# A graph layer in one launch: how many experts' weights are in flight, and how a 53-column unit's features are loaded

**Profile.** How to read it: one execution, slowest core, us unless ns; L and a number is a source line. 1 busy time by engine, 2 the same in 40 slices (tenths; PEclk the granted TensorE clock), 3 DMA queues, 4 the chain that set the end, 5 groups by cost and what they waited for, 6 DMA issues and landing times. The chain is left out here.

```text
span 1553.3 us, 28645 instructions
## 1 busy us (share of the span) xinstructions
PE 1422.2 (92%) x8206; PEld 877.4 (56%) x8207; DVE 1041.3 (67%) x2289; ACT 700.5 (45%) x1482; POOL 588.0 (38%) x641
## 2 busy tenths in 40 slices
PE   7999996999999999999969999999997288999986
PEld 3444433333333333333348887878886177999973
DVE  6988892566666666666648888888884533555538
ACT  4666662344444444444426555564653122232335
POOL 3311134777777777777600111111111112333320
PEclk8999996999999999999979999999998689999999
DMA  3434337888888888887767766767651297222226
GB/s 110 127 95 117 97 100 276 303 253 266 269 249 268 254 264 267 254 270 247 226 142 186 176 177 169 185 160 186 167 133 51 87 344 268 70 74 69 75 90 207
DMA packets 162510, 284.61 MB, mean 183 GB/s; under 512 B 30876, under 2 KB 110080, under 8 KB 162425
## 3 DMA queue, kind: packets, MB, share of 16 engines
q1 hardware_dynamic: 113783, 150.62, 34.4%
q0 software_dynamic: 39088, 123.83, 24.8%
q10 hardware_dynamic: 9554, 9.14, 2.1%
HBM read 240.74 MB, written 42.75 MB: 183 GB/s over the span
## 5 line engine op out<-in xcount | busy, mean ns | idle before, releaser
L941 POOL DMA_INDIRECT e_hid<-proj_kept,n_src x416 | 396.9, 954 | 144.8 <-issue 139.3
L956 PE MATMUL e_ps_h<-n_w1b,e_attr 128*128 128x512 f32 x832 | 393.4, 613 | 26.9 <-DVE e_hid L1038 14.2
L1038 DVE TENSOR_TENSOR e_hid<-e_ps_h,e_hid 128x1024 f32<-128x1024 f32 x207 | 252.3, 1224 | 155.1 <-PE e_ps_h L956 96.5
L1070 ACT ACTIVATE e_hid<-e_hid 128x1024 f32<-128x1024 f32 x207 | 218.7, 1056 | 299.4 <-DVE e_hid L1038 296.1
L956 PEld LDWEIGHTS e_ps_h<-n_w1b,e_attr 128*128 128x128 f32 x832 | 149.0, 191 | 273.4 <-issue 173.2
L1916 POOL DMA_INDIRECT rows_kept<-u_z,u_row x50 | 50.4, 1008 | 383.3 <-issue 314.2
L2050 ACT ACTIVATE m_hT<-m_ps_h,w_b 128x128 f32<-128x128 f32 x256 | 73.2, 368 | 189.3 <-PE m_ps_h L2009 150.3
L2110 POOL DMA_INDIRECT outs_kept<-m_y,m_to_row x64 | 77.6, 1212 | 200.0 <-DVE m_y L2067 191.8
L2009 PEld LDWEIGHTS m_ps_h<-m_zT,m_w_tile 128*128 128x128 f32 x1024 | 128.7, 198 | 7.7 <-DVE m_zT L2082 4.2
L2009 PE MATMUL m_ps_h<-m_zT,m_w_tile 128*128 128x128 f32 x1024 | 129.3, 281 | 3.4 <-DVE m_zT L2082 3.4
L1663 DVE TENSOR_TENSOR u_head_b<-u_head_a,u_head_b 128x2048 f32<-128x2048 f32 (+1 forms) x52 | 112.2, 2162 | 28.4 <-ACT u_head_b L1555 28.4
(11 more groups left out here) (278 smaller groups left out, 1921.2 us busy)
## 6 DMA issues: line engine op xcount, KB each, us to landing
e_attr<-in_attrT SPq DMA_DIRECT2D x34, 768.0 KB, 6.3
u_head_b<-qT_kept SPq DMA_DIRECT2D x96, 256.0 KB, 4.4
w_w<-in_ew SPq DMA_DIRECT2D x32, 512.0 KB, 5.6
u_head_a<-qT_kept SPq DMA_DIRECT2D x96, 128.0 KB, 3.3
m_z<-rows_kept ACTq DMA_DIRECT2D x64, 132.0 KB, 2.1
e_hid<-proj_kept,n_src POOLq DMA_INDIRECT x416, 3.8
proj_kept<-a_proj SPq DMA_DIRECT2D x24, 256.0 KB, 2.5
qT_kept<-a_qT SPq DMA_DIRECT2D x48, 128.0 KB, 2.5
```

The lines of the kernel that those rows point to most:

```text
L941: nc.gpsimd.indirect_dma_start(out=hid[slot][0:r, lane, :], out_offset=None, in_=d["proj"][:, :], in_offset=bass.IndirectOffsetOnAxis(ap=c ...
L956: last = nc.tensor.matmul(ps_h[j][0:r, lane % 2, :], attr[p][:, at:at + r], w1b[:, :], start=True, stop=True)
L1038: last = nc.vector.tensor_tensor(hid[slot][:, 2 * j:2 * j + 2, :], ps_h[j][:, :, :], hid[slot][:, 2 * j:2 * j + 2, :], ALU.add)
L1070: last = nc.scalar.activation(hid[slot][:, 2 * j:2 * j + 2, :], hid[slot][:, 2 * j:2 * j + 2, :], ACT.Relu)
```

**Old kernel.**

| what | value |
|---|---|
| profiled execution, its own time | 1555.08 us |
| its span | 1553.3 us |
| TensorE matmul, busy | 1422.2 us (92%) |
| VectorE, busy | 1041.3 us (67%) |
| ScalarE, busy | 700.5 us (45%) |
| update stage's last units | about 1150 to 1233 us |
| expert stage's weights issued | 1232.9 to 1294.5 us |
| token tiles' DMA that TensorE waited for, 1240 to 1330 us | 7.4 us in 6 waits |

**Task.**

```python
def _L0_mix_ref(x, Wqkv, bqkv, Wproj, bproj, temperature):
    ...  # q, k, v of 8 heads of 32
    y = A * einsum('bhni,bhnj,bhije->bhne', qn, qn, kv_mod) \
        + scale**2 * Bc * einsum('bhnd,bhde->bhne', qn, kv) + scale**4 * Cc * vsum
    y_norm, y = y[..., :1], y[..., 1:]
    return transpose(y / y_norm).reshape(B, N, H * D) @ Wproj.T + bproj

def _L0_ffn_ref(x, gate_w, gate_b, w1, b1, w2, b2, gamma, beta):
    topk_vals, topk_idx = top_k(x @ gate_w + gate_b, 2)
    h = relu(einsum('bsh,ehf->bsef', x, w1) + b1)
    expert_out = einsum('bsef,efh->bseh', h, w2) + b2
    ...  # weighted sum of the two chosen experts, residual, layernorm

xn = _layernorm(x)
x = x + _L0_gnn_ref(xn, ...) + _L0_mix_ref(xn[None], ...)[0]
return x + _L0_ffn_ref(_layernorm(x)[None], ...)[0]
```

**Patch.** In the update stage a narrow unit's head_a was loaded with one transfer for each head and line (16), its head_b with one for each head and half (16). Now one transfer takes all four heads: 4 for head_a, and 8 for head_b, which goes one block at a time; the waits count accordingly. The transfers of the wide units are the same in number and bytes. In the expert stage, expert 0 and 1 were issued at the start and expert e + 2 when expert e had landed; now expert 0 is issued at the start and expert e + 1 when expert e has landed.

```diff
--- before.py
+++ after.py
@@ -1273,26 +1273,26 @@
                     at = first * BLOCKS * H * WIDE + g // 2 * H * WIDE
                     return qT_d.offset + at + (2 * j + k) * WIDE
 
-                def lanes_of(g):
-                    return [(0, PER * WIDE)] if g < NU else [(h, LAST) for h in range(PER)]
-
                 def load_a(g):
 
-                    p, row, j = g % 2, BLOCKS * H * WIDE, g % 2 * 2
-                    for h, n in lanes_of(g):
-                        for line in range(LINES):
-                            to = head_a[p][line * HD:(line + 1) * HD, :, :].rearrange("f h n -> f (h n)")[:, h * WIDE:h * WIDE + n]
-                            sp.dma_start(to, bass.AP(tensor=qT_d.tensor, offset=features(line, j, h, g), ap=[[row, HD], [1, n]])).then_inc(a_in[p], 16)
+                    p, w, row, j = g % 2, width_of(g), BLOCKS * H * WIDE, g % 2 * 2
+                    for line in range(LINES):
+                        sp.dma_start(head_a[p][line * HD:(line + 1) * HD, :, 0:w],
+                                     bass.AP(tensor=qT_d.tensor, offset=features(line, j, 0, g), ap=[[row, HD], [WIDE, PER], [1, w]])).then_inc(a_in[p], 16)
 
                 def load_b(g):
 
-                    p, row, j = g % 2, BLOCKS * H * WIDE, g % 2 * 2
+                    p, w, row, j = g % 2, width_of(g), BLOCKS * H * WIDE, g % 2 * 2
                     for k in range(2):
-                        for h, n in lanes_of(g):
-                            for half in range(2):
-                                to = head_b[p][half * HD:(half + 1) * HD, 2 * k:2 * k + 2, :, :].rearrange("f b h n -> f b (h n)")[:, :, h * WIDE:h * WIDE + n]
-                                sp.dma_start(to, bass.AP(tensor=qT_d.tensor, offset=features(LINES - 1 + 2 * k * LINES, j, h, g),
-                                                         ap=[[row, HD], [LINES * row, 2], [1, n]])).then_inc(b_in[p][k], 16)
+                        for half in range(2):
+                            to, at = head_b[p][half * HD:(half + 1) * HD, 2 * k:2 * k + 2, :, :], features(LINES - 1 + 2 * k * LINES, j, 0, g)
+                            if g < NU:
+                                sp.dma_start(to.rearrange("f b h n -> f b (h n)"),
+                                             bass.AP(tensor=qT_d.tensor, offset=at, ap=[[row, HD], [LINES * row, 2], [1, PER * WIDE]])).then_inc(b_in[p][k], 16)
+                            else:
+                                for b in range(2):
+                                    sp.dma_start(to[:, b, :, 0:w],
+                                                 bass.AP(tensor=qT_d.tensor, offset=at + b * LINES * row, ap=[[row, HD], [WIDE, PER], [1, w]])).then_inc(b_in[p][k], 16)
 
                 def load_tail(g):
 
@@ -1549,7 +1549,7 @@
                 def spread(g, k):
 
                     p, w = g % 2, width_of(g)
-                    act.wait_ge(b_in[p][k], loads_of(g, 2, 2 * PER))
+                    act.wait_ge(b_in[p][k], loads_of(g, 2, 4))
                     if g >= 2:
                         act.wait_ge(s["attended"], g - 1)
                     nc.scalar.activation(head_b[p][2 * HD:P, 2 * k:2 * k + 2, :, 0:w], head_b[p][0:2 * HD, 2 * k:2 * k + 2, :, 0:w], ACT.Copy).then_inc(s["heads_spread"], 1)
@@ -1656,8 +1656,8 @@
                 def head(g, k):
 
                     p, w = g % 2, width_of(g)
-                    dve.wait_ge(a_in[p], loads_of(g, LINES, LINES * PER))
-                    dve.wait_ge(b_in[p][k], loads_of(g, 2, 2 * PER))
+                    dve.wait_ge(a_in[p], loads_of(g, LINES, LINES))
+                    dve.wait_ge(b_in[p][k], loads_of(g, 2, 4))
                     dve.wait_ge(s["heads_spread"], 2 * g + k + 1)
                     blocks = head_b[p][:, 2 * k:2 * k + 2, :, 0:w]
                     nc.vector.tensor_tensor(blocks, head_a[p][:, :, 0:w].unsqueeze(1).to_broadcast([P, 2, PER, w]), blocks, ALU.mult).then_inc(s["heads_made"], 1)
@@ -1976,14 +1976,13 @@
             def _(sp):
                 load_expert(sp, a, w, 0)
                 sp.dma_start(b1[:, :, :], a["eb1"].rearrange("f (e k) -> f e k", e=NE)).then_inc(w_in[0], 16)
-                load_expert(sp, a, w, 1)
                 for e in range(NE):
 
 
                     sp.wait_ge(w_in[e % AHEAD], 48 * (e // AHEAD + 1) + (16 if e % AHEAD == 0 else 0))
                     sp.sem_inc(weights_ready, 1)
-                    if e + 2 < NE:
-                        load_expert(sp, a, w, e + 2)
+                    if e + 1 < NE:
+                        load_expert(sp, a, w, e + 1)
                 sp.dma_start(c["xr_all"][:, 0:NT - 1, :], d["xr"][0:(NT - 1) * P, :].rearrange("(t n) e -> n t e", n=P)).then_inc(xr_in, 16)
                 sp.dma_start(c["xr_all"][0:LAST, NT - 1, :], d["xr"][(NT - 1) * P:N, :]).then_inc(xr_in, 16)
                 sp.dma_start(c["ffn_gamma_all"][:, :], rows(a["ffn_gamma"], P, D)).then_inc(xr_in, 16)
```

**Effect.** Change in run time: -0.62%.

The median goes from 1554.24 us (five runs) to 1544.17 us (five runs, 1542.72 to 1546.76); the ratio is 0.9938, with a 95% interval from 0.9916 to 0.9960. Timed again later beside two other kernels, the whole change took 1541.21 us against 1555.33 us, ratio 0.9921 (0.9900 to 0.9941).

| stretch | before, us | after, us |
|---|---|---|
| up to ScalarE's first pass over the last tile's hidden layer | 1183.31 | 1183.57 |
| from there to the first expert's load | 49.58 | 38.95 |
| from there to the last expert tile's sum | 270.72 | 268.54 |
| from there to the end | 49.69 | 50.34 |

The account below looks back on a forecast made before the run. SyncE's queue was taken to bound the update stage's end, and full DMA engines to cost time in the expert stage. 1554.7 - 7 - 6 - 1 + 1 gave about 1541 us, 8 in 10 between 1530 and 1550.

Parts of the forecast that it names:

- 7 us from the update stage: Update stage's end: merged loads issue earlier, three waits nearly vanish; about 8 us of TensorE idle time, 7 counted.
- 6 us from fewer stalls of the expert tiles: Expert stage: one expert in flight halves the backlog before a tile, returning about half of 14 us lost, 6 us.
- 1 us from an earlier first expert: Expert stage's start: the first expert lands a little earlier, a gain of 1 us.
- 1 us for a later second one: Expert stage: the second expert, needed by the second tile, may land about 1 us later than before.
- the 1176 forecast: Update stage: the last unit's loads issue near 1176 us and land before ScalarE asks at 1184 us.
- The small terms: Expert stage: first expert landing a little earlier, 1 us gained; second landing later, about 1 us lost.
- The way to the other side: Expert stage: TensorE waits about 2 us per early expert, tiles still queue; ends at 1556 us; chance of slower 0.04.

**Why the prediction was right, and which terms were off.**

The prediction was 1541 us: 7 us from the update stage, 6 us from fewer stalls of the expert tiles, 1 us from an earlier first expert, less 1 us for a later second one.

**The main cause is SyncE's queue at the end of the update stage, and it was named.** SyncE issues transfers one after another at about half a microsecond each. Before the change sixteen small head_a issues (8.96 us) stood in front of the last unit's head_b loads, which started at 1183.74 us while ScalarE needed them at 1184.2; ScalarE stood 7.3 us and TensorE 5.9. With four issues in place of sixteen the head_b loads start at 1175.07 us, near the 1176 forecast, and the wait is gone. With head_a's merge alone, and head_b's sixteen transfers left as they were, the stretch from the last tile's hidden layer to the first expert's load takes 38.90 us, the same as with both merged (38.89 to 38.95 us in four traces; 40.3 and 40.5 in two whose later matmuls ran at a lower clock), against 49.58 and 49.70 in the two traces without. So the stretch's 10.6 us come from the issue slots in front; that head_b itself became eight transfers adds nothing to be seen there.

**The size of that term was too small: 7 us forecast, 10.6 measured.** The waits alone, 5.9 and 2.0 us less a new one of 1.1, give 6.8, so the count of the waits was right. The rest is TensorE's clock, which the prediction left out. TensorE's timeline before the change, at the end of the update stage:

```profile
1192.54 2.07 PE L1443 MATMUL u_ps_o<-v_wproj,u_oT 128*128 128x256 f32 x4 [5.90 <-ACT u_oT L1562]
...
1199.34 5.56 PE L1370 MATMUL u_ps_o<-v_w,u_hT 128*53 128x256 f32 x16
1204.84 0.44 PE L1453 MATMUL u_ps_s<-k_ident,u_z 128*128 128x128 f32 x2
```

and the same work after it:

```profile
1186.91 1.13 PE L1443 MATMUL u_ps_o<-v_wproj,u_oT 128*128 128x256 f32 x4
...
1190.89 3.66 PE L1370 MATMUL u_ps_o<-v_w,u_hT 128*53 128x256 f32 x16
1194.48 0.44 PE L1453 MATMUL u_ps_s<-k_ident,u_z 128*128 128x128 f32 x2
```

The projection takes 1.13 instead of 2.07 us and the second layer 3.66 instead of 5.56, together 2.8 us; the small matmuls between them give about 1 us more. From the projection's start to the transposes in the last row it is 12.30 us before and 7.57 after; less the waits of 2.0 and 1.1 us in between, that is 3.8 us, and 6.8 and 3.8 make the 10.6. The windows of this stretch show the clock. Before:

```profile
1185.00:1205.00 20.00, 12.10 (x110) 7.83 (x110) 4.04 (x16) 3.72 (x11) 2.12 (x3) 0.66 0.17 48
```

After, up to the second layer:

```profile
1185.00:1190.80 5.80, 4.70 (x95) 3.83 (x94) 3.30 (x12) 2.88 (x10) 0.00 (x0) 1.00 0.09 28
```

The granted clock was 0.66 in the first, a mean between the engine's two levels of 1.2 and 2.4 GHz, following the 5.9 us in which it stood idle; without that idle time it stays at 1.00, the upper level, there and through the second layer (1190.8 to 1194.6 us).

**The forecast of 6 us from the expert tiles was too large, and its mechanism was wrong.** It said that one expert in flight halves the backlog of weights in front of a tile's rows and that about half of the 14 us lost during the stream comes back. A tile's rows did land sooner, in a median of 2.2 to 3.7 us in the four traces with one expert in flight against 5.5 to 5.7 in the four with two. But with four in flight they took 5.6 us as well, so the length of the queue of weights is not the cause. What differs is that the DMA engines are full with two in the stage's first 60 us (busy 0.98 to 1.00 of the time) and have gaps with one (0.75 or 0.76); that the gaps are the cause is argued from this, no run made gaps in another way. The Trainium skill's "DMA: Bandwidth & Descriptors", section "Queues, rings and completion order", says that each DMA engine takes turns among the queue rows it has work for, packet by packet. The tiles' rows and the weights are issued from different queues here, and the unchanged 5.6 us agrees with that rule.

TensorE's own waits for rows fell by less than 6 us. After the first tile they add up to 7.5 to 8.6 us over the stage in the four traces with two in flight and to 4.1 to 6.4 in the four with one, some 2.7 us less on the mean.

The early gain is also partly given back later. Over the first twelve intervals between VectorE's copies of successive tiles' weights, the four traces with two in flight took 56.3 to 61.4 us and the three with one and the same load behind the weights took 47.8 to 51.8. Over the next eighteen, with one in flight the stream is still running for the first ten or so, and they took 76.6 to 78.5 us against 69.9 to 74.2. Of some 9 us won on the mean, 5.6 are lost again. How this loss divides is not shown: with one in flight and the 3.2 MB load behind the weights held back, the eighteen intervals took 72.0 us, but with two in flight that load falls in the same intervals and was not held back.

The whole stage took 262.7, 265.0 and 268.5 us with one in flight and 268.8 to 270.7 with two: about 4 us on the mean and 2.2 in the first pair of profiles. The timed runs leave the size open: with the experts' order changed alone the kernel took 1550.02 us, ratio 0.9968 (0.9946 to 0.9989), which is 2 to 8 us less, and with the merged loads in both, one in flight took 1541.21 us and two 1545.42, with overlapping intervals.

**The small terms held.** The first tile's weights were in place 7.3 us after the first expert's issue instead of 8.2, a gain of 0.9; the second tile's 12.97 us after it instead of 11.92, a loss of 1.05.

**The way to the other side did not open.** It was that early experts with a single tile each would make TensorE wait for weights that now come one by one. VectorE waited 4.2 us for the second expert, once (2.3 us before), and 4.9 us in two waits for all experts together, against 4.5 in three before; over all traces it was 4.9 to 7.5 us with one in flight and 4.5 to 5.1 with two.

Too little for the update stage and too much for the expert stage nearly cancelled: 10.6 and some 2 to 4 us, against 7 and 6. That the sum came out near the measured times owes something to luck. The first measurement is 10 us lower, with an interval of 6 to 13 us, the second, by its ratio, 12 (9 to 16); the first pair of profiles differs by 11.9.

**What to carry to other kernels.**

Where one queue issues everything, count the issue slots in front of the transfer that somebody waits for: twelve issues fewer for each narrow unit, of loads that nobody waited for, ended a wait of 7.3 us that the profile put on another buffer. Add to a removed idle time what TensorE's clock gives back in the matmuls behind it; here that was 3.8 us on top of 6.8 us of idle time. With fewer weights in flight the small loads landed sooner here where the DMA engines had gaps (one expert for two), and not where only the queue was shorter (two for four); the stream then lasted longer, so judge such a change over the whole length of the stream.

**What the runs showed that was not expected.**

Doubling the weights in flight from two experts to four left the landing time of the tiles' rows at 5.6 us, though the weights' own rose from 5.4 to 8.8 us.

One wait of 2.09 us made a tile interval 8.0 us instead of 3.7: to the wait came 1.4 us in the eight matmuls after it (3.27 us instead of 1.89, at a granted clock of 0.59) and some 0.9 us between them. With one expert in flight and nothing held back such an interval, 6.9 to 8.7 us, is the twenty-fifth. When the 3.2 MB load in front of it was held back until 48 tiles were done, it moved to the fifty-second: no interval up to the thirtieth took over 6.8 us then, and the intervals from 31 to 60 took 116.2 us instead of 111.8.

The clock also makes equal programs differ: in the second profile of the whole change the tail of the update stage took 40.34 instead of 38.95 us, with a projection of eight matmuls at 3.56 instead of 2.13 us. The granted clock of the 5 us around it was 0.66 in that profile and 1.00 in the first, after the same matmuls and waits; why it fell in one of them is not shown.
